# Load order, engine of the diagonals, place of the down products and number format of the low-rank products in a four-layer conditional kernel

## What was changed

All loads of the start go through SyncE's queue in one order, with the small columns in front of the first layer-0 weight piece; the identity is made by GpSimd instead of loaded. The diagonals are made by ScalarE. `down(0)` runs behind `up(2)`, `down(1)` to `down(3)` behind `up(3)`; at the end `down(NT-3)` and `down(NT-2)` run behind `up(NT-1)`. The low-rank products are split in hi and lo and run in fp32r, two rows in one product. Parts of the weight splits, the routing and the layer-0 sums of row 1 change places.

```diff
@@ SyncE
+            sp.dma_start(cols_w0[:, 0:NCOLS + 2 * D], w0_d[:, 0:NCOLS + 2 * D]).then_inc(w0_in[0][0], 16)
+            for q in range(1, PAIRS):
+                load_w0(0, q)
+            sp.dma_start(mask[:, :], mask_d).then_inc(mask_in, 16)
+            load_w0(1, 0)
+            load_w0(1, 1)
+            for c in range(CB):
+                sp.dma_start(x_part(x_flat, 0, c), x_d[0, :, c, :]).then_inc(x0_in[c], 16)
+            load_w0(1, 2)
+            load_w0(1, 3)
...
-                if layer == 1 and i == 0:
+                if layer == 1 and i == 2:
                     sp.dma_start(b1[:, b, :], ...)
-                if n == 1:
+                if n == 3:
                     sp.dma_start(lora_b[:, :], lora_b_d).then_inc(lora_b_in, 16)
                     sp.dma_start(lora_a[:, :], lora_a_d).then_inc(lora_a_in, 16)
@@ TensorE
+                if n < 2 and c == 0:
+                    pe.wait_ge(w_lo_c0_ready, n + 1)
+                else:
+                    pe.wait_ge(w_lo_ready, n + 1)
...
+                product(lora_bank(g), lora_a_hi[:, :], lora_a_lo[:, :], [c * P],
+                        [lora_bw_hi[:, 2 * pair:2 * pair + 2, :].rearrange("p b d -> p (b d)")],
+                        [lora_bw_lo[:, 2 * pair:2 * pair + 2, :].rearrange("p b d -> p (b d)")], True, True, lora_done)
...
-            down(0)
             for n, k, i, layer, b, u in TILES[2:]:
                 if n == TILES1:
-                    lora(0)
-                    lora(1)
-                    down(n - 1)
-                    lora(2)
-                    lora(3)
+                    for g in range(2 * CB):
+                        lora(g)
...
                 else:
                     up(n, *x_parts(b), x_block(layer, b) if i == 0 else None)
+                    if n < TILES1:
+                        down(n - 2)
+                    elif n < NT - 2:
+                        down(n - 1)
+                    elif n == NT - 1:
+                        down(n - 2)
+                        down(n - 1)
+                if n == TILES1 - 1:
                     down(n - 1)
+                    down(n)
...
+            down(NT - 1)
             layer3(B - 2, 0)
-            down(NT - 1)
             layer3(B - 2, 1)
@@ ScalarE
-            act_e.dma_start(cols[:, :], cols_d).then_inc(cols_in, 16)
-            act_e.dma_start(ident[:, :], ident_d).then_inc(ident_in, 16)
-            act_e.dma_start(x_row(x_flat, 0), x_d[0]).then_inc(x_in[0], 16)
+            diagonals()
             act_e.wait_ge(route, 2)
             act_e.activation(r_exp[:, :, :], r_prob[:, :, :], ACT.Exp).then_inc(route_exp, 1)
+            prime(0)
+            split_w0(0, 0)
             split_x0(0)
-            split_w0(0, 0)
-            prime(0)
+            split_weights(0)
             split_w0(0, 1)
-            split_weights(0)
+            split_weights(1)
             split_x(1, 0, 0)
-            split_weights(1)
             split_x(1, 0, 1)
+            split_weights(2)
             for n, k, i, layer, b, u in TILES:
...
-                if n + AHEAD < NT:
+                if n in (TILES1 - 2, TILES1 - 1):
+                    split_hidden(n)
+                if 0 < n < NT - AHEAD and n != TILES1 - 1:
                     split_weights(n + AHEAD)
...
-                split_hidden(n)
-                if n in (1, 2):
-                    if n == 1:
+                if n not in (TILES1 - 2, TILES1 - 1):
+                    split_hidden(n)
+                if n in (0, 1):
+                    if n == 0:
                         act_e.wait_ge(rep_scaled_ready, 1)
                         act_e.wait_ge(lora_b_in, 16)
-                    weigh_lora(2 * n - 2)
-                    weigh_lora(2 * n - 1)
+                    weigh_lora(2 * n)
+                    weigh_lora(2 * n + 1)
+                if n == 1:
+                    act_e.wait_ge(lora_a_in, 16)
+                    act_e.activation(lora_a_hi[:, :], lora_a[:, :], ACT.Copy).then_inc(lora_a_hi_ready, 1)
@@ VectorE
-            diagonals()
             routing_first()
...
             mask_row0(1)
+            split_weights(0, 0)
             split_w0(0, 1)
             add_l0(0, 0)
-            split_weights(0, 0, 1)
+            split_weights(1, 0)
             split_x(1, 0, 0)
             add_l0(0, 1)
-            split_weights(1, 0, 1)
+            split_weights(0, 1)
             split_x(1, 0, 1)
+            split_weights(1, 1)
+            split_weights(2, 0, 1)
...
                 if n == 0:
-                    routing_second()
+                    split_lora_bw(0)
+                    split_lora_bw(1)
                 if n == 1:
+                    split_lora_bw(2)
+                    split_lora_bw(3)
+                    split_lora_a()
+                if n == 2:
                     sum_w0(1, 0)
@@ GpSimd
+            pool.wait_ge(zeros_ready, 1)
+            pool.affine_select(out=ident[:, :], in_=zeros[:, 0:P], pattern=[[1, P]], compare_op=ALU.not_equal, fill=1.0,
+                               base=0, channel_multiplier=-1).then_inc(ident_ready, 1)
```

More of the change, by code:

```diff
@@ L33 @@
 ROUTE_OFF = -3.0e38
-C_COND, C_REP, C_B0, C_B3, C_REV, NCOLS = 0, 32, 36, 38, 40, 48
+C_COND, C_REP, C_B0, C_B3, C_REV, NCOLS = 0, 32, 36, 38, 40, 64
 BU, BG, BD, NB1 = 0, TILES1, 2 * TILES1, 2 * TILES1 + CB
@@ L54, in block_at, with build @@
     return BLOCKS.index((layer, row, unit))
-def build(nc, x_d, cols_d, ident_d, w0_d, mask_d, w1_d, b1_d, w2_d, base_d, lora_a_d, lora_b_d, out_d):
+def build(nc, x_d, w0_d, mask_d, w1_d, b1_d, w2_d, base_d, lora_a_d, lora_b_d, out_d):
     ctx = ExitStack()
@@ L70, in build @@
         rep_scaled = sb("rep_scaled", [P, B])
-        cols = sb("cols", [P, NCOLS])
         b1 = sb("b1", [P, B, NB1])
@@ L89, in build @@
         expert = sb("expert", [P, 2 * B], I32)
-        sb("fill", [P, 24])
+        sb("fill", [P, 72])
         x = sb("x", [P, B, CB, T])
@@ L104, in build @@
         w_lo = sb("w_lo", [P, SPLIT, WT], F32R)
-        w0 = sb("w0", [P, CB, E, D])
+        cols_w0 = sb("cols_w0", [P, NCOLS + CB * E * D])
         mask = sb("mask", [P, CB * D])
@@ L115, in build @@
         diag = sb("diag", [P, E, P])
-        lora_bw = sb("lora_bw", [P, B, D])
+        lora_bw_hi = sb("lora_bw_hi", [P, B, D], F32R)
+        lora_bw_lo = sb("lora_bw_lo", [P, B, D], F32R)
         lora_a = sb("lora_a", [P, D])
+        lora_a_hi = sb("lora_a_hi", [P, D], F32R)
+        lora_a_lo = sb("lora_a_lo", [P, D], F32R)
         lora_b = sb("lora_b", [P, D])
@@ L125, in build @@
         aux_ps = psum("aux_ps", [P, CB, T])
-        cols_in = sem("cols_in")
+        x0_in = [sem(f"x0_in{c}") for c in range(CB)]
         x_in = [sem(f"x_in{b}") for b in range(B)]
         w0_in = [[sem(f"w0_in{m}_{q}") for q in range(PAIRS)] for m in range(CB)]
-        mask_in = [sem(f"mask_in{m}") for m in range(CB)]
+        mask_in = sem("mask_in")
         b1_in = [sem(f"b1_in{b}") for b in range(B)]
@@ L140, in build @@
         expert_ready = sem("expert_ready")
-        ident_in = sem("ident_in")
+        ident_ready = sem("ident_ready")
         zeros_ready = sem("zeros_ready")
@@ L158, in build @@
         w_lo_ready = sem("w_lo_ready")
+        w_lo_c0_ready = sem("w_lo_c0_ready")
         act_done = sem("act_done")
@@ L169, in build @@
         rep_scaled_ready = sem("rep_scaled_ready")
-        lora_bw_ready = sem("lora_bw_ready")
+        lora_bw_hi_ready = sem("lora_bw_hi_ready")
+        lora_bw_lo_ready = sem("lora_bw_lo_ready")
+        lora_a_hi_ready = sem("lora_a_hi_ready")
+        lora_a_lo_ready = sem("lora_a_lo_ready")
         lora_done = sem("lora_done")
@@ L179, in build @@
         x_flat = x[:, :, :, :].rearrange("p b c t -> p (b c t)")
+        cols = cols_w0[:, 0:NCOLS]
+        w0 = cols_w0[:, NCOLS:NCOLS + CB * E * D].rearrange("p (m e d) -> p m e d", m=CB, e=E)
         def x_part(t, b, c):
@@ L192, in cond, with lora_bank @@
             return cols[:, C_COND + b * E + e:C_COND + b * E + e + 1]
-        def lora_bank(b):
-            return [aux_ps[:, 0, :], aux_ps[:, 1, :], act_ps[:, 1, :], lin_ps[:, 1, :]][b]
+        def lora_bank(g):
+            return [aux_ps[:, 0, :], aux_ps[:, 1, :], act_ps[:, 1, :], lin_ps[:, 1, :]][g]
         def l3_bank(b, m, t):
@@ L221, in store, with load_w0 @@
                     sp.dma_start(out_d[b, :, m, t:t + count], x[:, b, m, t:t + count]).then_inc(out_stored, 16)
[L223 to L226, removed]
+            def load_w0(m, q):
+                a = NCOLS + (m * E + 2 * q) * D
+                sp.dma_start(cols_w0[:, a:a + 2 * D], w0_d[:, a:a + 2 * D]).then_inc(w0_in[m][q], 16)
+            sp.dma_start(cols_w0[:, 0:NCOLS + 2 * D], w0_d[:, 0:NCOLS + 2 * D]).then_inc(w0_in[0][0], 16)
[8 more added lines that the diff above has]
+            load_w0(1, 3)
             sp.wait_ge(expert_ready, 1)
@@ L276, in up_block @@
                     pe.wait_ge(w_hi_ready, n + 1)
-                    pe.wait_ge(w_lo_ready, n + 1)
```

(145 more changed lines are left out.)

## The computation

```python
# x (4, 512, 256), cond_8 (4, 8)
# layer 0: a mixed dense layer
w_bot = einsum('bg,got->bot', cond_8, weight * mask[None])
x = x + einsum('bnt,bot->bno', x, w_bot) + bias
# layer 1: one expert per row (argmax of cond_8), hidden 512
up, gate = x @ wu.T + bu, x @ wg.T + bg
x = x + (silu(up) * gate) @ wd.T + bd
# layer 2: top 2 of 8 experts and a shared one, hidden 1024, weights from a softmax
x = x + sum(w_e * ((gelu(x @ g_e) * (x @ u_e)) @ d_e)) + shared(x)
# layer 3: dense plus low rank (R = 16), weighed by cond_8
x = x + x @ W_base.T + b_base + 2 * sum_e(cond_8[b, e] * (x @ As[e].T) @ Bs[e].T)
```

## Baseline

| what | value |
|---|---|
| median of three runs | 504.55 us (504.28 to 504.7) |
| the profiled execution's own time | 504.03 us |
| its span in the trace | 502.2 us |
| TensorE matmul busy | 495.0 us (99%) |
| VectorE busy | 343.6 us (68%) |
| ScalarE busy | 259.7 us (52%) |
| granted TensorE clock | full in all slices |
| chain that ended last, TensorE's share | 96% |
| one `w_hi` (ScalarE, 128x768) | 838 ns |
| one half of `w_lo` (VectorE, 128x384) | 554 ns |
| one `hid_hi` (ScalarE), one `hid_lo` (VectorE) | 632 ns, 691 ns |

### Its profile

The page is one execution under the profiler, slowest core; times in us unless marked ns, Lnnn a source line. Parts: engine busy times, 40 slices in busy tenths (PEclk is TensorE's granted clock), DMA queues, the critical chain, the costliest instruction groups (busy, mean ns, idle before and its releaser), DMA issues.

```text
span 502.2 us, 6522 instructions
## 1 busy us (share of the span) xinstructions
PE 495.0 (99%) x2175; PEld 406.4 (81%) x2175; DVE 343.6 (68%) x606; ACT 259.7 (52%) x407; POOL 0.2 (0%) x4
## 2 busy tenths in 40 slices
PE   8899999999999999999999999999999999999997
PEld 5688888888888888888888888888888888888885
DVE  4687886877877677676676756576575666655645
ACT  3575564555565353555664545356654555444441
POOL 0000000000000000000000000000000000000000
PEclk9999999999999999999999999999999999999999
DMA  8953332223332243233323343233333243331002
GB/s 270 355 156 111 113 94 95 72 85 118 104 94 73 85 137 99 92 95 94 95 95 95 95 134 97 64 95 94 99 94 114 75 123 95 94 95 32 2 0 85
DMA packets 20769, 51.66 MB, mean 103 GB/s; under 512 B 2944, under 2 KB 3840, under 8 KB 20736
## 3 DMA queue, kind: packets, MB, share of 16 engines
q1 hardware_dynamic: 20304, 50.62, 32.4%
q10 hardware_dynamic: 432, 0.61, 0.4%
HBM read 49.13 MB, written 2.10 MB: 102 GB/s over the span
## 4 chain that ended last, share of the span: by engine, by line
PE 96%; DVE 2%; DMA 1%; ACT 0%; issue 0%; ACTq 0%; DVEq 0%
PE act_ps L260 10%; PE act_ps L262 10%; PE act_ps L261 10%; PE lin_ps L262 10%; PE acc_ps L260 10%; PE lin_ps L261 10%; PE lin_ps L260 10%; PE acc_ps L262 10%; PE acc_ps L261 10%; PE acc_ps L323 1%; PE aux_ps L262 1%; PE aux_ps L260 1%; PE aux_ps L261 1%; DMA ident<-ident_in 1%; PE aux_ps L350 0%; DVE x L694 0%
## 5 line engine op out<-in xcount | busy, mean ns | idle before, releaser
L658 DVE TENSOR_TENSOR hid<-lin_ps,act 128x512 f32<-128x512 f32 x96 | 66.4, 692 | 103.1 <-PE lin_ps L262 103.0
L649 DVE TENSOR_TENSOR w_lo<-raw,w_hi 128x384 fp32r<-128x384 f32 (+1 forms) x222 | 122.9, 554 | 0.0
L420 ACT ACTIVATE act<-act_ps 128x512 f32<-128x512 f32 x96 | 57.4, 598 | 122.1 <-PE act_ps L262 122.1
L426 ACT ACTIVATE hid_hi<-hid 128x512 fp32r<-128x512 f32 x112 | 70.8, 632 | 86.4 <-DVE hid L658 73.4
L414 ACT ACTIVATE w_hi<-raw 128x768 fp32r<-128x768 f32 x112 | 93.9, 838 | 0.0
L666 DVE TENSOR_TENSOR hid_lo<-hid,hid_hi 128x512 fp32r<-128x512 f32 x112 | 77.4, 691 | 23.8 <-ACT hid_hi L426 23.8
L260 PE MATMUL act_ps<-x_hi,w_hi 128*128 128x512 f32 x228 | 88.8, 390 | 0.8 <-DVE x_lo L642 0.8
L262 PE MATMUL act_ps<-x_hi,w_lo 128*128 128x512 f32 x228 | 88.5, 388 | 0.0
L261 PE MATMUL act_ps<-x_lo,w_hi 128*128 128x512 f32 x228 | 88.5, 388 | 0.0
L260 PE MATMUL acc_ps<-hid_hi,w_hi 128*128 128x512 f32 x224 | 87.5, 390 | 1.0 <-DVE hid_lo L666 1.0
L260 PE MATMUL lin_ps<-x_hi,w_hi 128*128 128x512 f32 (+1 forms) x226 | 87.7, 388 | 0.0
(11 more groups left out here) (78 smaller groups left out, 314.6 us busy)
## 6 DMA issues: line engine op xcount, KB each, us to landing
raw<-w_in SPq DMA_DIRECT2D x112, 384.0 KB, 3.0
w<-w_in SPq DMA_DIRECT2D x8, 256.0 KB, 5.9
out<-x SPq DMA_DIRECT2D x7, 256.0 KB, 3.6
x<-x_in SPq DMA_DIRECT2D x3, 512.0 KB, 4.6
x<-x_in ACTq DMA_DIRECT2D x1, 512.0 KB, 5.9
mask<-mask_in SPq DMA_DIRECT2D x2, 128.0 KB, 5.9
base<-base_in SPq DMA_DIRECT2D x1, 256.0 KB, 7.8
out<-x SPq DMA_DIRECT2D x2, 128.0 KB, 2.1
```

The source lines that it names most:

```text
L420: act_e.activation(act[:, n % 2, :], act_ps[:, n % 2, :], func, bias=bias).then_inc(act_ready, 1)
L426: act_e.activation(hid_hi[:, n % 2, :], hid[:, n % 2, :], ACT.Copy).then_inc(hid_hi_ready, 1)
L649: ins = dve.tensor_tensor(w_lo[:, n % SPLIT, a:z], raw[:, n % RAW, a:z], w_hi[:, n % SPLIT, a:z].bitcast(F32), ALU.subtract)
L658: ins = dve.tensor_tensor(hid[:, n % 2, :], lin_ps[:, n % 2, :], act[:, n % 2, :], ALU.mult)
```

## Expected

TensorE was taken to bound the kernel, busy for 495.0 of 502.2 us. The terms summed as 504.55 - 1.0 + 0.5 = 504.05; the forecast said 503.9 us, with a range of 502.4 to 505.0.

## On the chip

New time over old: 0.9956, so close to no change.

| | before | after |
|---|---|---|
| median of six runs | 504.41 us (503.99 to 505.5) | 502.6 us (502.41 to 502.75) |
| the traced execution's own time | 504.03 us | 502.75 us |
| its span | 502.2 us | 500.8 us |
| first layer-1 matmul | 17.14 us | 16.61 us |
| from there to the first matmul of tile 4 | 21.54 us | 21.02 us |

The medians differ by 1.8 us, or 0.36%. The ratio on record, which is not that of these two medians, is 0.9956 with a 95% interval of 0.9943 to 0.997: a small gain, but clear of noise. The two traces differ by 1.4 us in span: 0.53 before layer 1, 0.52 in tiles 0 to 3, 0.12 between there and the last layer-3 row, 0.23 behind it.

The account below looks back on a forecast made before the run.

Parts of the forecast that it names:

- the start: Before layer 1: the layer-0 sum follows the warm-up, ending near 5.2 us, so layer 1 starts about 1.0 us earlier.
- the first tiles: First layer-1 matmul to tile 4: the stretch takes about 22.0 us instead of 21.5, 0.5 longer.
- The slower way: At the start: late first weight tiles and ScalarE's splits hold up layer 0, leaving 505.2 us; chance of slower 0.13.
- if the later pieces keep ahead: Layer-0 sum: condition that later weight pieces arrive in time, for layer 1 to start about 1.0 us earlier.
- the wait moves: Tiles 0 to 3: the 1.04 us wait goes, but w_lo and hid_lo of tile 3 come late.
- that of the low-rank products: First tiles: 16 passes of about 3.4 us become 12 fp32r products of 2.7 us, 0.7 us less.
- the price of the new waits: Tile 3: w_lo about 0.75 us after TensorE wants it, hid_lo about 1.9 us late for down(3).
- adding up ScalarE and VectorE in their order: First tiles: the reckoning that put w_lo of tile 3 about 0.75 us late and hid_lo about 1.9 us late.
- The end: Last tiles: the 0.29 us wait before the last layer-3 row goes, about 0.3 us is given back; net nothing.
- The mechanism: Last tile: hid_hi must wait for the buffer that the delayed down(NT-3) frees, giving about 0.3 us back.

## Afterwards

### Why the prediction was wrong

The forecast was 503.9 us, 0.65 us less than before. It came out at 502.6, 1.8 us less, inside the range, but with two terms of the sum wrong and one effect unseen. That it is inside is in part luck: the start gave half a microsecond less than forecast and the first tiles one more. (The slower way, named as 505.2 us, is by the forecast's own terms 504.55 + 0.5 = 505.05; either figure lies above the range, which ended at 505.0.)

**The start, forecast to gain 1.0 us, gained 0.53 in the traces.** The forecast said that the layer-0 sum can follow the warm-up once the identity is made on chip and the columns ride in the first piece. It did follow, at 4.90 us instead of 6.25. But the identity made on chip isn't what this hangs on: with columns and identity loaded through ScalarE's queue and the diagonals on VectorE, as before, the identity was there at 4.81 us and not at 5.82, and the sum started at 5.24. Why the same load landed a microsecond earlier stays open.

The step that failed here is the condition "if the later pieces keep ahead": the seventh layer-0 piece, queued behind x, made TensorE wait 0.70 us at 10.94. That wait isn't the limit either. With x loaded behind all layer-0 pieces the sum didn't wait, and layer 1 started only 0.23 us earlier, at 502.61 us in all: TensorE then waited 0.48 us for the second half of the layer-0 weights, which ScalarE splits behind the first weight tile, and that tile is there only at 12.5 us. The forecast had named this hold-up as its way to a slower time; it took back part of the gain, and not more.

**The first tiles, forecast to lose 0.5 us, gained 0.52.** That the wait moves was right: it went from down(0) to up(3) and down(3). Its size was not: 0.32 and 0.96 us of idle time (0.48 and 1.12 counted from where the next matmul would start in a dense stretch) instead of 0.75 and 1.9. Wherever two matmuls of this stretch start more than 0.25 us apart, the time beyond their usual 0.227 us adds up to 1.80 us in the kernel before and to 1.88 us in the changed one. So the waits moved at the same cost, and the gain is that of the low-rank products, 3.30 - 2.75 = 0.55 us (forecast 0.7).

The step that failed is the price of the new waits, "adding up ScalarE and VectorE in their order". Recorded durations put end to end are too long. In the trace two scalings recorded as 0.90 us are followed by the next instruction 0.80 us after their start (22.49 to 23.29); over a dozen instructions that comes to about a microsecond, an estimate. The Trainium skill, page "ScalarE: Activation LUTs", section "What ACT_TABLE_LOAD costs", says that back-to-back ACTIVATEs overlap by about 93 ns; this trace agrees, with 0.10 us for the pair and the one behind it. That the overlap is the whole difference is not shown. The 0.5 us doesn't follow from the forecast's terms either: 1.04 and 0.7 off, 0.75 and 1.9 on make 0.9 us longer if the two waits add, and 0.2 if the second contains the first.

The two parts of this stretch are substitutes. With the low-rank products alone back in fp32 the kernel took 502.83 us, with the down products alone in their old places 502.7, with both undone 503.22. The fp32r splits delay hid_lo of tile 3 by at least what the shorter products save, once down(3) stands ahead of the low-rank products: without them down(3) starts 0.80 us earlier (32.57 against 33.37), and the products take 0.52 us more.

**The end, forecast as nothing, was nothing.** From the end of the projections of tile 110 to the last layer-3 row, with the same products in between, the two traces take 9.97 and 9.98 us. The mechanism held too: hid_hi of the last tile waited for the delayed down product until 489.40 us.

**What the forecast didn't see is what the idle stretch ahead of the sum costs.** It priced the 1.04 us between warm-up and sum as 1.04 us. The kernel before has two groups of times, near 504 and near 506 us; of its 67 executions beside the other kernels, 30 lay in the upper one. In its second trace (505.62 us) the sum ran after that idle stretch at half pace for about 3 us, 634 ns a matmul instead of 379, and layer 0 started 1.57 us later than in the first. Three more warm-up matmuls, which cut the idle stretch to 0.18 us, took the upper group away (503.7 to 504.78 us). The changed kernel has no gap there, and its times lie within 0.34 us. In its trace the sum runs at the full pace from 4.90 us. That is one execution: with the low-rank products back in fp32, which leaves the start as changed, the sum ran at half pace until about 6.3 us, and layer 1 still started at 16.59 us, as the wait for the seventh piece was almost gone. So part of the steadiness is that a slow beginning of the sum is hidden by the loads. The longer warm-up and the changed kernel both shorten the gap and lengthen the work ahead of the rise; the runs don't separate these two.

**The main cause of the measured gain** is the start. With its loads and diagonals alone as before, the kernel took 503.68 us instead of 502.6 and spread over 2 us; with both parts of the first tiles undone it took 503.22. That is 1.08 and 0.62 us of the 1.8, and by the medians of the spans 0.65 and 0.35. The shares are not sharp. The traces give the start and the first tiles the same half microsecond (0.53 and 0.52). And with the loads and diagonals undone the old start doesn't come back: the sum began at 5.30 us, without the old gap, waited for pieces, and layer 1 began at 17.80 us, later than the 17.14 of the kernel before. So that 1.08 and 0.62 come near 1.8 proves nothing. Which of the loads carries the start isn't settled: x alone on the second queue took 502.6 us, columns, identity and diagonals alone 502.81, and the mask in two halves was not tried alone.

### What to carry to other kernels

Measure the start-to-start distance of instructions in the trace, not their durations, before adding up a chain of ten or more on one engine. Keep TensorE busy from its warm-up into the first real matmul: a gap of one microsecond there cost 1.57 us beyond its length in one of two traces, and only a second trace or the spread of the times shows it. Before adding a second remedy for a wait, undo the first on paper: two that shorten the same stretch need not add up.

### What the runs showed of the hardware

The same program, started the same way, ran its first 3 us after an idle stretch of 1.03 or 1.04 us either at 379 or at 634 ns a matmul. The warm-up ahead of it ran at the slow pace throughout in both traces, nine matmuls of 512 columns in 4.02 us, 0.43 us apart (the lower level, 1.2 GHz), against 0.23 us in the dense stretches later. The granted clock of the profile reads 1.00 in all of this, so that here the durations tell the pace. Without a gap the full pace began at different times, too: by 4.90 us in the trace of the changed kernel, and near 6.3 us in that of the kernel with the low-rank products back in fp32, whose start is the same.

The Trainium skill, page "TensorE: Matmul & The Clock Gate", section "What's actually happening", says that "the default state is throttled, and activity releases the throttle", and that the moment of release varies from run to run with the phase in which the first matmul falls. The traces agree that it varies. The page has it vary by 500 ns to either side; here the first matmul started at 1.19 or 1.20 us in each trace, and the full pace began by 4.90, by 6.25, near 6.3 and near 9 us, a wider range, so that the measurement decides.
